# Where a float32 state is kept between its two bfloat16 parts, when GpSimd's additions run, and loops written out

### Which function is being tuned?

```python
# L0: gated cell
a = xw_t + prev_h @ Wh
i, f, o = sigmoid(a[:, :H]), sigmoid(a[:, H:2*H]), sigmoid(a[:, 2*H:3*H])
g = tanh(a[:, 3*H:])
next_c = f * prev_c + i * g
next_h = o * tanh(next_c)
...
# L3: leaky cell
gate = sigmoid(h @ Wh.T + z_t @ Wz.T + b)
h_new = tanh(h * leak + gate * z_t)
...
x = x + L0(x, cond)                 # recurrence 1
x = x + L1(x, cond[:, None, :])     # 16-tap convolution, a diagonal scan, two projections
x = x + L2(x, cond)                 # dense layer with a low-rank part
x = x + L3(cond, x)                 # recurrence 2
```

### What was edited?

The new states are multiplied out once more, both in float32, into a part of a PSUM bank that was unused (h_new, beside the gates), and the low parts are made from there; the float32 copy of the first state in SBUF is copied from PSUM after the low parts. GpSimd no longer starts an addition at the gate sum; all of its work in a step waits for the cell sum. The loops of the four engines that had them are written out; TensorE's program is the same.

```diff
-        og, cpg = p_ol[:, 0:4 * W1], p_cpg[:, 0:3 * W1]
+        og, cpg, h_new = p_ol[:, 0:4 * W1], p_cpg[:, 0:3 * W1], p_ol[:, 4 * W1:6 * W1]
...
-        def iterations(engine, body):
-
-            for c in range(6):
-                body(c, c % 2)
-            with engine.Fori(6, NCH - 1, 2) as c:
-                body(c, 0)
-                body(c + 1, 1)
-            for c in range(NCH, NCH + 4):
+        def iterations(body):
+
+            for c in range(NCH + 4):
                 body(c, c % 2)
...
                     if slot:
-                        pool.wait_ge(b_sum, n + 1)
+                        pool.wait_ge(cp_new, n + 1)
                     if s in (0, 1) and has_mid(c):
                         window(c, p, 2 + s)
-                    conv_adds(c, adds[:1])
-
-                    if slot:
-                        pool.wait_ge(cp_new, n + 1)
-                    conv_adds(c, adds[1:])
+                    conv_adds(c, adds)
...
                     tt(h_v[:, lo * KT:hi * KT, 1, :].rearrange("p (x k) b -> p x k b", k=KT),
                        og_v[:, lo:hi].rearrange("p x (k b) -> p x k b", b=B),
                        parts_at(0, h3_at, lo, hi).rearrange("p x (k b) -> p x k b", b=B), ALU.mult).then_inc(h_split, 1)
-                    if l0:
-                        tt(stage[:, h0_at:h0_at + W1], og[:, 0:W1], tanhc, ALU.mult).then_inc(h_f32, 1)
-                        dve.wait_ge(h_f32, n + 1)
+                    tt(parts_of(h_new, 2)[:, lo:hi], og_v[:, lo:hi], parts_at(0, h3_at, lo, hi), ALU.mult).then_inc(h_made, 1)
+                    dve.wait_ge(h_made, n + 1)
                     dve.wait_ge(h_split, 2 * n + 3)
                     tt(h_v[:, lo * KT:hi * KT, 2, :].rearrange("p (x k) b -> p x k b", k=KT),
-                       parts_at(h0_at, h3_at, lo, hi).rearrange("p x (k b) -> p x k b", b=B),
+                       parts_of(h_new, 2)[:, lo:hi].rearrange("p x (k b) -> p x k b", b=B),
                        h_v[:, lo * KT:hi * KT, 1, :].rearrange("p (x k) b -> p x k b", k=KT),
                        ALU.subtract).then_inc(h_split, 1)
+                    if l0:
+                        nc.vector.tensor_copy(stage[:, h0_at:h0_at + W1], h_new[:, 0:W1]).then_inc(h_f32, 1)
```

More of the change, by code:

```diff
@@ L208, in cond_resid_kernel @@
         fcig_done, hlgz_done, cp_new = sem("fcig_done"), sem("hlgz_done"), sem("cp_new")
-        h_split, h_f32 = sem("h_split"), sem("h_f32")
+        h_split, h_made, h_f32 = sem("h_split"), sem("h_made"), sem("h_f32")
         halo_moved, win_done, win_hi, win_lo, u_mm = (sem(n) for n in ("halo_moved", "win_done", "win_hi", "win_lo", "u_mm"))
@@ L362, in body @@
                     sync.dma_start(x_in[:, :], xT[c + 2, :, :]).then_inc(x_loaded, 16)
-            iterations(sync, body)
+            iterations(body)
             sync.wait_ge(out_stored, 16 * NCH)
@@ L478, in body @@
                         z_low(c, 0, p, 0)
-            iterations(pool, body)
+            iterations(body)
         SETUP_ACT = {}
@@ L640, in body @@
                         nc.scalar.activation(conv_s[0][:, :], conv[:, :], ACT.Copy).then_inc(conv_hi, 1)
-            iterations(act, body)
+            iterations(body)
         @block.tensor
@@ L1116, in body @@
                     recurrences(c, p, s)
-            iterations(dve, body)
+            iterations(body)
 _OUT = "out_dram"
```

### What does the profiler show before the change?

One profiled execution on the slowest core, in us unless ns is written; L12 is line 12 of the kernel. 1 busy time (PEld: TensorE's weight loads), 2 busy tenths in 40 slices (PEclk: granted clock), 3 DMA queues, 4 the chain that ended last, 5 costly groups with the idle time before them and its releaser, 6 DMA issues.

```text
span 3207.6 us, 226889 instructions
## 1 busy us (share of the span) xinstructions
PE 2889.9 (90%) x102314; PEld 2157.9 (67%) x102314; DVE 2573.6 (80%) x7112; ACT 1705.7 (53%) x4793; POOL 1340.3 (42%) x1578
## 2 busy tenths in 40 slices
PE   4778999999999999999999999999999999999765
PEld 3546677777776677777667777676677777767553
DVE  5778888888888888888888888888888888888864
ACT  4556555555555555555555555555555555555532
POOL 1664444444434434444443444444444443444520
PEclk9999999999999999999999999999999999999875
DMA  4420000000000000000000000000000000000000
GB/s 187 158 85 22 17 18 18 25 25 25 18 24 18 23 20 24 25 24 18 25 18 18 24 25 25 18 25 18 18 24 25 24 19 23 25 18 18 17 16 15
DMA packets 19029, 97.17 MB, mean 30 GB/s; under 512 B 2017, under 2 KB 2017, under 8 KB 14961
## 3 DMA queue, kind: packets, MB, share of 16 engines
q1 hardware_dynamic: 18032, 82.46, 7.0%
HBM read 65.68 MB, written 16.78 MB: 26 GB/s over the span
## 4 chain that ended last, share of the span: by engine, by line
PE 60%; DVE 22%; ACT 8%; issue 6%; DMA 2%; POOL 1%; DVEq 0%; POOLq 0%; SPq 0%; ACTq 0%
PE p_fig L712 15%; PE p_fig L748 9%; PE p_fig L743 7%; PE p_m L777 6%; PE p_og L763 5%; PE p_og L720 5%; PE p_og L729 4%; PE p_og L754 4%; PE p_proj L654 4%; DVE gates_turned L1072 3%; DVE states_split L1108 2%; DVE o_gate_turned L1078 2%; DVE p_c_pre_g L1095 2%; DMA stage<-pieces_dram 2%; DVE fc_hl_ig_gz L1090 2%
## 5 line engine op out<-in xcount | busy, mean ns | idle before, releaser
L391 POOL TENSOR_TENSOR conv<-conv,conv_products 128x256 f32<-128x256 f32 x960 | 696.1, 739 | 1185.9 <-DVE o_gate_sums L1081 1096.9
L523 ACT ACTIVATE p_fig<-small_params 128x384 f32<-128x384 f32 x513 | 253.4, 494 | 894.2 <-DVE gates_turned L1072 889.0
L712 PE MATMUL p_fig<-wx_lo,x_split 128*32 128x384 bf16 x8192 | 429.2, 330 | 126.9 <-ACT p_fig L523 126.2
L1072 DVE STREAM_TRANSPOSE gates_turned<-p_fig 128x384 f32<-128x384 f32 x512 | 297.2, 581 | 232.9 <-PE p_fig L748 203.1
L748 PE MATMUL p_fig<-wh_hi,states_split 128*32 128x384 bf16 x8192 | 427.4, 328 | 37.0 <-DVE states_split L1108 33.4
L743 PE MATMUL p_fig<-wh_lo,states_split 128*32 128x384 bf16 x8192 | 430.5, 328 | 6.1 <-issue 2.1
L712 PE MATMUL p_fig<-wx_hi,x_split 128*32 128x384 bf16 x8192 | 425.2, 328 | 0.0
L541 ACT ACTIVATE conv_products<-stage,small_params 128x256 f32<-128x256 f32 x960 | 420.8, 497 | 0.0
L955 DVE SCALAR_TENSOR_TENSOR p_conv<-stage,small_params,p_conv 128x256 f32<-128x256 f32 x896 | 403.4, 478 | 0.7
L1108 DVE TENSOR_TENSOR states_split<-stage,states_split 128x128 bf16<-128x128 f32 (+1 forms) x566 | 319.7, 565 | 64.3 <-DVE stage L1105 6.3
L712 PEld LDWEIGHTS p_fig<-wx_lo,x_split 128*32 128x32 bf16 x8192 | 171.8, 96 | 285.6 <-ACT p_fig L523 163.2
(11 more groups left out here) (166 smaller groups left out, 6377.3 us busy)
## 6 DMA issues: line engine op xcount, KB each, us to landing
stage<-pieces_dram SPq DMA_DIRECT2D x20, 1024.0 KB, 5.1
x_in<-xT_dram SPq DMA_DIRECT2D x34, 512.0 KB, 3.3
x_res<-xT_dram SPq DMA_DIRECT2D x32, 512.0 KB, 3.4
out_dram<-stage SPq DMA_DIRECT2D x32, 512.0 KB, 3.0
stage<-pieces_dram SPq DMA_DIRECT2D x4, 2048.0 KB, 10.2
stage<-pieces_dram SPq DMA_DIRECT2D x1, 768.0 KB, 15.6
small_params<-small_dram SPq DMA_DIRECT2D x1, 620.0 KB, 3.4
x_res<-pieces_dram SPq DMA_DIRECT2D x1, 256.0 KB, 16.4
```

Of the source, the lines that this page charges most:

```text
L391: nc.gpsimd.tensor_tensor(t, t, prod[:, (n % RING) * C:(n % RING + 1) * C], ALU.add).then_inc(conv_add, 1)
L712: mm(rows(p_a, j, 0, NA), x_stat(pn, k, sn), gates(wx, a, k, j, 0, NA), start=False, stop=False, skip_group_check=True)
L1072: nc.vector.transpose(tza[:, :], p_a[:, 0:NA]).then_inc(a_turn, 1)
```

### What were the times without the change?

| | |
|---|---|
| median time | 3230.15 us |
| the profiled execution's own time, its span | 3210.84 us, 3207.6 us |
| TensorE (PE) busy | 2889.9 us (90%) |
| VectorE (DVE) busy | 2573.6 us (80%) |
| ScalarE (ACT) busy | 1705.7 us (53%) |
| GpSimd (POOL) busy | 1340.3 us (42%) |
| mean granted TensorE clock | 0.976 |
| chain that ended last | PE 60%, DVE 22%, ACT 8%, issue 6%, DMA 2%, POOL 1% |
| of it, DVE lines | L1072 3%, L1108 2%, L1078 2%, L1095 2%, L1090 2% |

### What happened to the run time?

Faster: a run takes 1.0% less time than it did.

The changed kernel takes 3197.4 us (4 runs, 3195.45 to 3200.47) against 3230.35 us for the kernel before (4 runs beside it): a ratio of 0.9895, 95% interval 0.9879 to 0.9911, or 33 us less. Forecast were 3160 us, 70 us less, and 3100 us as the lower end, 3205 us as the upper one: the direction and the range held, and the gain is less than half of the one forecast.

A forecast was written before the change was run, and what follows sets the result against it. TensorE limits steps with dense work; elsewhere two recurrences set the pace through VectorE and ScalarE. Shorter VectorE operations 45 us, loops 20, a few more from freer VectorE: together about 70, giving 3160 us, between 3100 and 3205.

The forecast's parts named there:

- The durations: VectorE: subtraction for the low parts, about 280 ns excess avoided by a PSUM operand; cell sum from 397 to about 290 ns.
- the 0.3 us a step: VectorE, per step: about 0.2 us net from the subtraction after the longer float32 product, another 0.1 us from the cell sum.
- The count of steps on the path: Of 458 full steps (137 us at 0.3 us each), only 150 counted as on the path: 45 us gained.
- the step sized 45 us: TensorE's weight loads waited 88.1 us in 143 places for the subtraction; 150 steps counted, 45 us gained.
- The loops: VectorE's L1072: writing loops out removes ten waits for nothing visible, 22.8 us, which look like loop jumps; say 20 us gained.
- The way to a slower end: GpSimd's later additions run into the next step's gate sums: 0.3 us in 300 steps, giving 3300 us; chance of slower 0.07.

### Why was the prediction right in direction and wrong in size?

**The main cause.** The change gained 33 us instead of the 70 forecast because TensorE, once it waited less for VectorE, waited for its own program instead. Its instructions are loaded in packets of 256, and the profile shows it idle, with its operands ready, at many of the places that lie 256 instructions apart. In the set of runs in which both kernels were traced near their usual times, the change gained only 15 us (3256.5 to 3241.66 us): over 2100 us TensorE's other idle time fell from 85.5 to 46.4 us, and its wait for the program rose from 48.2 to 84.0 us. With 64 TensorE instructions fewer in a step and the same columns streamed (the o gate's input product in one matmul with that of the other gates), that wait is 1.1 us before the change and 2.6 us after, and the same change takes the kernel from 3168.25 to 3101.89 us, 66 us less.

**The durations: right, but one of them came from another part of the change.** The forecast was that the subtraction that makes the low parts, with one operand in PSUM, would fall from 570 to about 292 ns because GpSimd's additions no longer hold it up, and that the sum that forms the new cell state would fall from 397 to about 290 ns with no GpSimd addition beside it. They measured 292 and 300. That GpSimd is what holds up the subtraction with two SBUF operands was shown by moving GpSimd's work behind the cell sum without the PSUM copy: the subtraction then takes 785 ns instead of 557, and the kernel 21 us more than with the loops alone written out. The Trainium skill, SBUF — State Buffer, section "SBUF: two separate sides", says that VectorE with two SBUF inputs and GpSimd exclude each other for a whole instruction; the 785 and 292 ns agree. The cell sum needed no move of GpSimd's work: with the loops alone written out it took 303 ns, although GpSimd's addition ran beside it in 74% of the steps between 800 and 2900 us, as before (75%). GpSimd started 0.08 instead of 0.23 us after the gate sum there, and was nearly done when the cell sum began. So 0.1 of the 0.3 us a step belongs to the loops, and the forecast had the right sum with that part in the wrong place.

**The count of steps on the path: the step that failed.** The forecast took 88.1 us that TensorE's weight loads waited for the low parts of the states, counted 150 steps with 0.3 us each, and put the 45 us down as time. It took for granted that TensorE runs on when the wait ends sooner. It does so only as far as its instructions are there. The wait did go, from 88.1 to 0.9 us at the first recurrence's products, but the wait for the program took most of it back, as the numbers above show; at the second recurrence's state products alone it was 31.7 us before and 45.3 us after in that set of runs. Where the program keeps up, the step sized 45 us holds: between the kernels with fewer instructions a round of 16 steps without a loop jump fell from 90.4 to 88.9 us, or 1.5 us; over the 32 rounds that is about 48 us.

**The loops: the wait was read rightly, and its worth came out only in part.** Ten waits of 22.8 us for nothing visible were taken for loop jumps, worth 20 us. Between the kernels with fewer instructions, where rounds of one kind hardly differ, this held: before the change rounds that end with a jump took 92.27 us, others 90.40, which is 1.87 us a jump or 24 us in 13 jumps, and after it both kinds took about 88.9. With all instructions the loops written out alone gave 15 us (3258.24 to 3243.41 us, 8 to 22 by the interval), and TensorE's wait for the program stood at 67.1 us. That the rest was taken by that wait is likely and not shown, since the kernel before was not traced in that set of runs.

**The way to a slower end: seen, without its effect on the time.** GpSimd's additions do reach the next step's gate sums: the first of them rose from 374 to 430 ns. Whether that costs time is not separated: with the low parts from PSUM and the loops written out, but GpSimd starting early, the kernel measured 0.9914 of the time before (0.9885 to 0.9942), and with GpSimd behind the cell sum 0.9895 in one set of runs and 0.9945 in another. Cutting most of VectorE's convolution work out of the changed kernel took 216 us of VectorE's busy time away and brought no gain (0.994), but TensorE waited 77.8 us for its program there, which would have hidden one.

**What the page had shown.** "issue" had 6% of the chain, and I read it only where it stood beside VectorE's loops. TensorE's own share of it, 12.2 us at one line with every operand ready, was the sign that another limit stood right behind, and the profiled execution showed little of it: it took 3210.84 us, 19 us less than the median of the timed runs. The Trainium skill, Runtime: NRT & Kernel Launch, section "Instruction fetch mechanics", says that programs come in 16 KB blocks of 256 instructions, as the 800 packets for 13.11 MB show here. It also says that this loading is hidden because instructions are dispatched more slowly than blocks arrive. On TensorE here it is not: 84.0 us of idle time in 2100, down to 2.6 with 16% fewer instructions.

### What carries over to other kernels?

Before a wait of the busiest engine is booked as a gain, ask what that engine will wait for next, and look for the waits on "issue" in its own rows: if they recur at a fixed count of instructions, it is short of program and not of work. A wait taken away elsewhere then comes back there in part. Fewer and wider matmuls with the same columns freed TensorE from it (140 us in the changed kernel, 88 us in the one before), and afterwards the gain on the other engines showed. When one change has several parts, the same duration can be shortened by more than one of them; time each part alone before a gain is put down to one.

### What did the runs show of the hardware?

- TensorE's wait for its program differs between executions of one kernel: the kernel before had 19.1 us of it in a stretch of an execution of 3210.84 us and 48.2 us in one of 3253.23 us. What differs is open. The median time of a 16 KB packet of its program in the stretch was 0.96 and 1.04 us, but 0.98 us in the changed kernel's execution with 84.0 us of the wait.
- The wait gathers where many short matmuls follow each other: 32 matmuls of 128 columns take 0.45 us, 32 of 384 take 1.3. In the changed kernel of the first set of runs 48 of the 92 longer stops (over 0.4 us from one instruction to the next) fell on the second recurrence's state products, L754.
- A VectorE sum with both operands in SBUF that began beside a GpSimd addition ended 0.16 us (median) after that addition did, in the kernel before (0.45 us long) as well as with the loops alone written out (0.30 us); with no addition beside it, it took 0.30 us.
